# Row marks from a 16-bit table, steps shared with the vector engine, routing weights between the tiles, later weight halves

**Profile.** How to read it: one execution, slowest core, us unless ns; L and a number is a source line. 1 busy time by engine, 2 the same in 40 slices (tenths; PEclk the granted TensorE clock), 3 DMA queues, 4 the chain that set the end, 5 groups by cost and what they waited for, 6 DMA issues and landing times. The chain is left out here.

```text
span 1572.8 us, 37508 instructions
## 1 busy us (share of the span) xinstructions
PE 1414.7 (90%) x8673; PEld 1196.2 (76%) x8674; DVE 1027.5 (65%) x2067; ACT 905.3 (58%) x2048; POOL 615.0 (39%) x704
## 2 busy tenths in 40 slices
PE   7999899999843999999999999999981689999998
PEld 5887566667622888989898889888871578888888
DVE  5555488876687576777777666666635556766642
ACT  5555588873375576767676666766641334444442
POOL 1222387761142222222223233323217476666422
PEclk9999699999955999999999999999995799999999
DMA  6221791001171487878777877777638464444200
GB/s 220 81 88 54 262 362 53 2 5 54 54 314 31 158 275 275 286 265 293 259 256 271 288 251 251 263 237 261 228 113 281 140 180 136 134 137 135 80 14 28
DMA packets 93284, 278.19 MB, mean 177 GB/s; under 512 B 12757, under 2 KB 12886, under 8 KB 92502
## 3 DMA queue, kind: packets, MB, share of 16 engines
q1 hardware_dynamic: 69526, 199.67, 36.2%
q0 software_dynamic: 23680, 77.61, 16.0%
HBM read 209.07 MB, written 76.81 MB: 182 GB/s over the span
## 5 line engine op out<-in xcount | busy, mean ns | idle before, releaser
L1205 POOL DMA_INDIRECT xg<-h_rows,idx x168 | 180.8, 1076 | 463.9 <-PE m_x L1243 454.3
L1258 PE MATMUL m_g<-wgu_high,bxTh 128*128 x660 | 235.4, 357 | 3.5 <-DVE bxTl L1329 3.1
L1258 PE MATMUL m_g<-wgu_low,bxTh 128*128 x660 | 223.1, 338 | 0.0
L1258 PE MATMUL m_g<-wgu_high,bxTl 128*128 x660 | 223.0, 338 | 0.0
L1658 PE MATMUL f_g<-x4T_high,ffn_gu 128*128 128x256 f32 x704 | 176.6, 293 | 10.4 <-DVE f_hid L1836 5.9
L1658 PE MATMUL f_g<-x4T_low,ffn_gu 128*128 128x256 f32 x704 | 169.6, 282 | 0.0
L1329 DVE TENSOR_TENSOR bxTl<-m_x,bxTh 128x512 fp32r<-128x512 f32 x166 | 114.8, 692 | 81.0 <-ACT bxTh L1396 65.4
L1063 DVE TENSOR_TENSOR wgu_low<-raw_gu,wgu_high x61 | 107.3, 1759 | 82.6 <-ACT wgu_high L1053 79.3
L1414 ACT ACTIVATE y<-m_y 128x512 f32<-128x512 f32 x164 | 98.3, 600 | 104.4 <-PE m_y L1278 88.1
L1548 POOL DMA_INDIRECT G<-y_rows,slot x128 | 131.9, 1031 | 51.8 <-issue 47.5
L1278 PE MATMUL m_y<-wd_high,hidTm 128*128 x328 | 143.8, 439 | 5.2 <-DVE hidTm L1343 3.6
(11 more groups left out here) (264 smaller groups left out, 3312.7 us busy)
## 6 DMA issues: line engine op xcount, KB each, us to landing
raw_gu<-in_exp_gu SPq DMA_DIRECT2D x64, 768.0 KB, 6.6
y_rows<-y SPq DMA_DIRECT2D x164, 256.0 KB
raw_d<-in_exp_d SPq DMA_DIRECT2D x64, 512.0 KB, 7.4
y_rows<-zero SPq DMA_DIRECT2D x64, 256.0 KB, 3.4
ffn_gu<-ffn_gu_words SPq DMA_DIRECT2D x1, 5632.0 KB, 22.2
raw_c<-in_ctxT SPq DMA_DIRECT2D x16, 256.0 KB, 2.6
X<-in_x SPq DMA_DIRECT2D x4, 1024.0 KB, 5.7
h_rows<-h SPq DMA_DIRECT2D x16, 256.0 KB, 2.0
```

Source lines behind the costliest of these rows:

```text
L1205: eng.indirect_dma_start(xg[:, u, :].bitcast(F32), None, h_dram, bass.IndirectOffsetOnAxis(ap=idx[half][:, u:u + 1], axis=0)).then_inc(s_g ...
L1258: m = eng.matmul(pg[u % 2][:, 0:2 * I], xT[l][:, u % 2, c, :], W.gu[r][:, buf * DC + c, :], start=c == 0 and n == 0, stop=c == DC - 1 and ...
```

**Starting point.**

- median of 3 runs: 1570.71 us (1570.06 to 1575.04)
- profiled execution: time, span: 1574.58 us, 1572.8 us
- PE, DVE, ACT, POOL busy, share of the span: 90%, 65%, 58%, 39%
- stretch 447 to 496 us: PE, DVE, ACT, POOL busy: 24.08, 44.64, 47.26, 19.05 us of 49
- the same stretch, granted TensorE clock: 0.50
- high half of gate and up (`wgu_high`), ScalarE, mean of 64: 1.49 us
- low half of gate and up (`wgu_low`), VectorE, mean of 61: 1.76 us
- `experts`, first matmul: 511.90 us from the start of the span

**Computes.**

```python
logits = x @ gate_weight.T                      # 2048 x 64
scores = softmax(logits)
topk_w, topk_idx = top_k(scores, 8)
topk_w = topk_w / sum(topk_w, -1)
# tokens sorted by expert, then by ragged_dot
g, u = tokens @ w_gate[e], tokens @ w_up[e]     # 512 -> 192 each
out = (silu(g) * u) @ w_down[e]                 # 192 -> 512
y = sum(out_of_each_choice * topk_w, over the 8 choices)
```

**Modification.** Row marks are compared against a float16 table in SBUF, where before a float32 copy in PSUM was read. Of the eight steps of a tile VectorE makes one (two in the last four tiles), as a comparison times 2. The work on the routing weights is cut in pieces, which VectorE does between tiles 0 and 11 of the lists. `place` makes only the high half of expert 0; its low half and both halves of experts 1 and 2 are made in `experts`, on ScalarE and VectorE, and GpSimd makes none; the loads of experts 3 and 4 move to `experts` too.

```diff
@@ place: tables and PSUM @@
-        it_i, it_row, it_blk = sb("it_i", [P, NTAB + 1], I32), sb("it_row", [P, P]), sb("it_blk", [P, NTAB + 1], F16)
+        it_i, it_row, it_blk = sb("it_i", [P, NTAB + 1], I32), sb("it_row", [P, P], F16), sb("it_blk", [P, NTAB + 1], F16)
-        prow, plist = ps("prow", [P, P]), ps("plist", [P, NTAB + 1])
+        plist = ps("plist", [P, NTAB + 1])
+        STEPS = lambda t: 1 if t < 12 else 2
@@ place, gpsimd @@
-            eng.wait_ge(s_tab, 1)
             eng.tensor_tensor(marked[:, :, :], mask16[:, :, :], order[:, :].unsqueeze(1).to_broadcast([P, NT, E]), ALU.mult).then_inc(s_mark, 1)
-            for n in range(NWB):
-                W.low_gu(eng, n, n)
-                W.low_d(eng, n, n)
@@ place, scalar @@
-            eng.activation(prow[:, :], it_row[:, :], ACT.Copy).then_inc(s_row, 1)
...
-            for n in range(NWB - 1):
-                W.high_gu(eng, n, n)
-                W.high_d(eng, n, n)
+            W.high_gu(eng, 0, 0)
+            W.high_d(eng, 0, 0)
             eng.wait_ge(s_step, 1)
             for t in range(NT):
                 peL.wait(eng, t - 2, "list")
-                for k in range(K):
+                for k in range(K - STEPS(t)):
                     m = eng.activation(hotb[:, t % 2, k, :], it_blk[:, :], ACT.Sign, bias=step[:, t, k:k + 1])
                 actH.done(m, "hot")
-                if t == NT // 2:
-                    W.high_gu(eng, NWB - 1, NWB - 1)
-                    W.high_d(eng, NWB - 1, NWB - 1)
@@ place, sync @@
-            for n in range(NWB, NWB + 2):
-                W.raw_free(eng, n - NWB, s_apart)
-                W.load(eng, n, n - NWB, W.s_landing[NWB])
-                if n == NWB:
-                    W.landed(eng, W.s_landing[NWB], 1)
@@ place, vector @@
+            def halves(n):
+                if n == 0:
+                    eng.wait_ge(s_exp, 1)
+                    link(eng.tensor_scalar(part[:, :, :], words, 16, None, ALU.arith_shift_right))
+                else:
+                    link(eng.tensor_scalar(part[:, :, :], words, 0xFFFF, None, ALU.bitwise_and))
+            def with_experts():
+                eng.wait_ge(s_mark, 1)
+                link(eng.tensor_tensor(both[:, :, :], part[:, :, :], marked[:, :, :], ALU.add))
+            def sort(n, tiles):
+                for t in tiles:
+                    last = eng.max(found[n][:, t, :], both[:, t, :])
+                link(last)
...
             for t in range(NT):
                 peL.wait(eng, t - 2, "list")
                 for k in range(K):
-                    m = eng.tensor_scalar(hotr[:, t % 2, k, :], prow[:, :], row_f[:, t, k:k + 1], tok_half[:, t:t + 1], ALU.is_equal, ALU.mult)
+                    eng.tensor_scalar(hotr[:, t % 2, k, :], it_row[:, :], row_f[:, t, k:k + 1], tok_half[:, t:t + 1], ALU.is_equal, ALU.mult)
+                for k in range(K - STEPS(t), K):
+                    m = eng.tensor_scalar(hotb[:, t % 2, k, :], it_blk[:, :], blk_f[:, t, k:k + 1], 2.0, ALU.is_gt, ALU.mult)
                 dveH.done(m, "hot")
...
+                if t in (0, 5):
+                    halves(t // 5)
+                if t in (1, 6):
+                    with_experts()
+                if t in (2, 7):
+                    sort(t // 5, range(NT // 2))
+                if t in (3, 8):
+                    sort(t // 5, range(NT // 2, NT))
+                if t in (4, 9):
+                    whole(t // 5)
+                if t == 4:
+                    sums()
+                if t == 10:
+                    placed()
+                if t == 11:
+                    weighted()
@@ experts, sync, ahead of the first store @@
+            W.raw_free(eng, 0, s_apart)
+            W.load(eng, NWB, 0, W.s_landing[NWB])
+            W.landed(eng, W.s_landing[NWB], 1)
+            W.raw_free(eng, 1, s_apart)
+            W.load(eng, NWB + 1, 1, W.s_landing[NWB])
@@ experts, vector @@
             eng.tensor_copy(identr[:, :], ident[:, :]).then_inc(s_identr, 1)
+            W.low_gu(eng, 0, 0)
+            W.low_d(eng, 0, 0)
...
             turned(0, 0)
             turned(1, 1)
+            W.low_gu(eng, 1, 1)
             hidden(0, 0)
+            W.low_d(eng, 1, 1)
-            def one(b, u, before):
+            def one(b, u, before, first):
                 turned(b + 2, u + 2)
+                if first and u == 0:
+                    W.low_gu(eng, 2, 2)
...
                 lows(b, u)
+                if first and u == 0:
+                    W.low_d(eng, 2, 2)
@@ experts, scalar @@
                 turned(b + 2, u + 2)
+                if first and u == 0:
+                    W.high_gu(eng, 2, 2)
+                    W.high_d(eng, 2, 2)
...
             turned(0, 0)
             turned(1, 1)
+            W.high_gu(eng, 1, 1)
+            W.high_d(eng, 1, 1)
             silu(0, 0)
```

More of the change, by code:

```diff
@@ L854, in place @@
         prank, pcnt = [ps(f"prank{i}", [P, 512]) for i in range(2)], ps("pcnt", [P, E])
-        prow, plist = ps("prow", [P, P]), ps("plist", [P, NTAB + 1])
+        plist = ps("plist", [P, NTAB + 1])
+        STEPS = lambda t: 1 if t < 12 else 2
         s_signs, s_iota, s_count, s_first, s_slot = sem("l_signs"), sem("l_iota"), sem("l_count"), sem("l_first"), sem("l_slot")
-        s_row, s_step, s_sub, s_exp, s_mark = sem("l_row"), sem("l_step"), sem("l_sub"), sem("l_exp"), sem("l_mark")
+        s_step, s_sub, s_exp, s_mark = sem("l_step"), sem("l_sub"), sem("l_exp"), sem("l_mark")
         s_tab, s_tab2, s_apart = sem("l_tab"), sem("l_tab2"), sem("l_apart")
@@ L989, in _, with whole, sums, placed @@
             eng.sem_inc(s_tab, 1)
-            eng.wait_ge(s_row, 1)
+            words = L[:, :, :].bitcast(I32)
+            def halves(n):
[11 more added lines that the diff above has]
+                link(last)
+            def whole(n):
+                link(eng.tensor_copy(bits[n][:, :, :], found[n][:, :, :]))
+            def sums():
+                link(eng.reduce_sum(total[:, :], e8[:, :, :], axis=AX.X))
+                link(eng.reciprocal(winv[:, :], total[:, :]))
+            def placed():
+                link(eng.tensor_scalar(bits[0][:, :, :], bits[0][:, :, :], 16, None, ALU.logical_shift_left))
+                link(eng.tensor_scalar(bits[1][:, :, :], bits[1][:, :, :], 0xFFFF, None, ALU.bitwise_and))
+            def weighted():
+                link(eng.tensor_tensor(bits[0][:, :, :], bits[0][:, :, :], bits[1][:, :, :], ALU.bitwise_or))
+                link(eng.tensor_tensor(w8[:, :, :], bits[0][:, :, :].bitcast(F32), winv[:, :].unsqueeze(2).to_broadcast([P, NT, K]), ALU.mult))
             for t in range(NT):
@@ L1363, in one, with blocks, bits_of, group @@
                 lows(b, u)
+                if first and u == 0:
+                    W.low_d(eng, 2, 2)
                 return e
-            def group(i):
+            def blocks(i, first):
                 before = begun(eng, i * GB - 2)
                 for u in range(GB):
-                    before = one(i * GB + u, u, before)
+                    before = one(i * GB + u, u, before, first)
+            def bits_of(i, chunk):
+                dveB.wait(eng, i - 1, "bits")
+                dveB.done(eng.tensor_tensor(low_bits[:, :], low_bits[:, :], all_bits[:, bass.ts(chunk, D)], ALU.bitwise_or), "bits")
+            def group(i):
+                blocks(i, False)
                 with eng.If(i < 2 * FC):
-                    dveB.wait(eng, i - 1, "bits")
-                    dveB.done(eng.tensor_tensor(low_bits[:, :], low_bits[:, :], all_bits[:, bass.ts(eng.snap(i % (2 * FC), min_val=0, max_val=2 * FC - 1), D)], ALU.bitwise_or), "bits")
+                    bits_of(i, eng.snap(i % (2 * FC), min_val=0, max_val=2 * FC - 1))
             used = used_groups(eng, endb)
-            begin = 0
+            blocks(0, True)
+            bits_of(0, 0)
+            begin = WORDS_AT[0]
             for r, chunks in enumerate(rounds):
-                with eng.Fori(begin, WORDS_AT[r]) as i:
-                    group(i)
+                if begin < WORDS_AT[r]:
+                    with eng.Fori(begin, WORDS_AT[r]) as i:
+                        group(i)
                 eng.wait_ge(s_words[r], 16 * len(chunks))
```

**Forecast.** The prediction took ScalarE's steps to bound the list stage, which nothing overlaps at its end. 18.5 us gained there minus 2 us lost at the experts' start made 16.5 us net, giving 1554.2 us, range 1549.5 to 1561.

**Effect.** The changed kernel takes 1564.03 us (median of 6 runs, 1561.61 to 1569.76) against 1570.83 us (median of 6). The medians are 6.8 us apart. The forecast was 1554.2 us with a range from 1549.5 us; the measured time lies above its top of 1561.

The account below looks back on a forecast made before the run.

Parts of the forecast that it names:

- 128 marks at 0.14 to 0.16 us, so ScalarE goes on setting the loop, and the stage loses 18.5 us: List stage: VectorE's marks stay under ScalarE's steps, so the stage ends near 485.7 instead of 504.2, 18.5 us less.
- the forecast's 33 to 35: List stage: VectorE's predicted total in us for 128 marks, 20 steps at 0.2 and 10.6 us of routing weights.
- ScalarE's 38: List stage: ScalarE's predicted 108 steps after the change, 38.2 us, taken to set the loop.
- The weights' 10.6 us vanish from the end: End of the list stage: VectorE's 10.6 us of routing weights no longer precede the list copy, given that VectorE keeps up.
- Fewer steps for ScalarE shorten the loop: List stage: ScalarE makes 108 steps, 2.48 us a tile for ten tiles and 2.12 for four, where a tile took 2.83.
- The halves of experts 0 to 2 cost 1 to 2 us at the experts' start, expert 0's fitting into idle time: Experts' start: first halves fit VectorE's 6.55 us idle; the third expert's delay hidden values about 2 us, TensorE 1 to 2.
- That the halves leave the list stage was counted as a cost alone: Experts' start: halves made there by VectorE and ScalarE were entered as 2 us against the list stage's 18.5 us gain.
- The loads of experts 3 and 4 come later but in time: Experts' start: these later weight loads were claimed to arrive in time, with no cost of their own given.
- the forecast's own sum: Whole kernel: 18.5 us gained in the list stage minus 2 us lost at the experts' start, net 16.5 us.

**Why the forecast had the direction right and the size wrong.**

The change makes the kernel 0.47% faster, 7.4 us, because VectorE's sum of work in the list stage became smaller: a row mark read from float16 in SBUF follows the last one after 0.223 us, from float32 in PSUM after 0.325. With the marks from PSUM put back alone the kernel took 1579.73 us against 1572.53 before the change, and the list stage was 68.07 us long, where it had been 67.55 before the change and 55.58 after it. Before the change ScalarE set the loop over the tiles, and VectorE's 10.6 us for the routing weights followed it; now VectorE does both in 43.1 us and works without a pause from the first mark to the last.

- *The forecast: 128 marks at 0.14 to 0.16 us, so ScalarE goes on setting the loop, and the stage loses 18.5 us.* This is the step that failed. A mark costs 0.223 us. The forecast took its price from 16 MAX8 at 0.133 us, which read no factors from tiles. Measured by itself the same comparison takes 0.102 us with two constants, 0.163 with one factor from a tile, 0.223 with two. VectorE's sum is 128 x 0.223 + 20 x 0.18 + 10.6 for the weights = 42.7 us in place of the forecast's 33 to 35, above ScalarE's 38, and the stage shrank by 12.0 us.
- *The weights' 10.6 us vanish from the end.* They left the end, but on the engine that now sets the stage they still count. Put back behind the tiles, with all else as changed, they cost 2.5 us of stage, and the kernel took 1569.19 us against 1572.53 before the change (0.9967).
- *Fewer steps for ScalarE shorten the loop.* Not by themselves: with all steps on ScalarE the kernel took 1564.60 us against 1572.09 (0.9957), no difference from the changed kernel's 0.9953. They and the moved weights stand in for each other: with all steps on ScalarE the last one ended 43.25 us after the first mark, and 10.6 us of weights behind it would make 53.9 us to the list copy, an estimate, in place of the changed kernel's 44.8. This wasn't run.
- *The halves of experts 0 to 2 cost 1 to 2 us at the experts' start, expert 0's fitting into idle time.* This step failed too. They cost 4.6 us at the third block. Expert 0's did fit into VectorE's idle time, but GpSimd's two index copies, on which the first gather hangs, took 3.01 us beside them in place of 0.32. With these two low halves given to GpSimd in the list stage the copies took 0.32 us and the first turn came 2.9 us sooner after the lists. Of the other 1.7 us, 1.2 come behind the first turn, where ScalarE and VectorE make the halves of experts 1 and 2, near what was forecast; 0.5 stand already at the first turn, between the first gather and it, with the load of expert 3 under way, and no run separates them.
- *That the halves leave the list stage was counted as a cost alone.* It also keeps VectorE's work on SBUF free. With all of them in the list stage the kernel took 1577.12 us against 1572.53 (1.0031), as VectorE's operations on SBUF stood still for 15.5 us beside GpSimd's low halves of about 17. Only 5.3 of the 15.5 fell on marks; 10.2 fell on four small operations ahead of them, which GpSimd met because it didn't wait for the block table as it had before the change. That the marks would have been held in their place is argued from those 5.3 and wasn't run.
- *The loads of experts 3 and 4 come later but in time.* This stays open. To the last block the changed kernel took 7.2 us longer than before the change, 2.6 more than at the third, and one profile of each kernel can't tell a late cost from drift.

With the two sizes put right the forecast's own sum is 12.0 - 4.6 = 7.4 us, which is the measured 0.47% of 1570.83. That it comes out to the tenth is luck: by the last block of the same profile the sum is 12.0 - 7.2 = 4.8 us. The sum to the third block gives +4.9 us for the marks from PSUM, -4.8 for the weights behind the tiles, -6.9 for all steps on ScalarE, -5.2 for the low halves of expert 0 on GpSimd and +3.7 for all halves in the list stage, where the ratios make +7.4, -5.2, -6.8, -2.8 and +4.9: within 2.5 us each.

Two statements of the Trainium skill bear on this. "SBUF — State Buffer", section "SBUF: two separate sides", says that VectorE and GpSimd share one pair of ports as an exclusive lock for a whole instruction, taken by VectorE when it runs in a two-port mode or, against a GpSimd instruction that reads SBUF, when it reads two inputs from SBUF. The traces agree: `slot_f` waited out GpSimd's 3.42 us and took 3.26 instead of 0.23, and the index copies took 3.01 instead of 0.32 beside VectorE's subtractions of two SBUF tensors.

"VectorE: DVE Perf Modes", section "The perf-mode tier table (the rule you actually need)", has `tensor_scalar` at four values a cycle for 16 bits in SBUF and two for float32. At the page's 0.96 GHz four values a cycle make an estimated 0.26 ns a column. The trace agrees: 64 columns fewer saved 0.016 us, 0.25 ns a column.

What stays open: how the 0.060 us of a factor arises, and what the 0.1 to 3.4 us are that the five kernels with late halves lose between the third and the last block.

**What to carry to other kernels.**

Price a short operation from one with the same operands: at 128 columns the factors read from tiles cost 0.12 of 0.22 us and the columns 0.03. When work moves to an engine that was just below the limit, sum that engine first; here it became the limit. Taken out alone, the interleaved weights were worth 2.5 us and the shared steps nothing, but two parts that can replace each other each look cheap when only one is taken out. And before VectorE's tables go from PSUM to SBUF, see what GpSimd does in that stretch, and the other way round: here each stopped the other for a whole instruction, 3.26 us in place of 0.23 and 3.01 in place of 0.32.

**What the runs showed of the hardware.**

- An operation of VectorE that reads one SBUF tensor (128 x 128, float32 or float16) stood still while GpSimd ran a subtraction of two SBUF tensors: 3.26 and 2.27 us in place of 0.23 for float32, eight marks from float16 7.15 us in place of 1.88. Marks from PSUM did not (0.325 us each beside it), and MAX8 beside GpSimd's product `marked` did not (16 in 2.12 us, as 2.13 elsewhere).
- The hold works in the other direction too: GpSimd's two copies of 128x4 took 3.01 us in place of 0.32 beside VectorE's subtractions.
- Each per-partition factor read from a tile adds 0.060 us to the distance of two comparisons: 0.102, 0.163, 0.223 us for none, one and two.
- The same mark takes 0.223 us from float16 in SBUF, 0.257 from float32 in SBUF and 0.325 from float32 in PSUM.
